# Ten of the 48 evictions of the heads' projections by ScalarE alone, with an identity product in PSUM

**Trace summary.** How to read it: one execution, slowest core, us unless ns; L and a number is a source line. 1 busy time by engine, 2 the same in 40 slices (tenths; PEclk the granted TensorE clock), 3 DMA queues, 4 the chain that set the end, 5 groups by cost and what they waited for, 6 DMA issues and landing times.

```text
span 634.9 us, 16313 instructions
## 1 busy us (share of the span) xinstructions
PE 562.7 (89%) x5394; PEld 289.0 (46%) x5394; DVE 518.2 (82%) x1136; ACT 340.1 (54%) x675; POOL 249.3 (39%) x456
## 2 busy tenths in 40 slices
PE   4899899968878799967999999999999779996997
PEld 2444588725644255533444343333433325553443
DVE  6798886877889778848899999999999786766896
ACT  3878776555545333434555565555655463343654
POOL 3475010301772168872344443444334100234452
PEclk9999999987998799979999999999999899997999
DMA  8600200240000000002566656666666000001110
GB/s 316 214 2 2 69 3 2 40 117 2 4 2 0 2 2 3 3 1 69 155 179 176 175 170 162 180 181 169 163 173 182 4 2 2 2 3 31 38 50 33
DMA packets 34912, 48.89 MB, mean 77 GB/s; under 512 B 6756, under 2 KB 26800, under 8 KB 34472
## 3 DMA queue, kind: packets, MB, share of 16 engines
q1 hardware_dynamic: 34424, 47.40, 26.4%
q10 hardware_dynamic: 432, 0.73, 0.3%
HBM read 47.29 MB, written 0.82 MB: 76 GB/s over the span
## 4 chain that ended last, share of the span: by engine, by line
PE 44%; DVE 41%; ACT 6%; issue 4%; POOL 3%; DMA 1%; DVEq 0%; ACTq 0%; POOLq 0%
PE PS L228 29%; DVE PS L1115 9%; DVE SHARED L1264 5%; DVE SHARED L1789 4%; DVE PS L1128 3%; PE PS L2021 2%; ACT SHARED L1093 2%; PE PS L2027 2%; DVE MB L1915 2%; ACT SHARED L1064 2%; PE PS L1893 2%; DVE REC L2035 1%; DVE PS L1915 1%; DVE STAT L394 1%; DVE XN L410 1%
## 5 line engine op out<-in xcount | busy, mean ns | idle before, releaser
L1093 ACT ACTIVATE SHARED<-PS 128x512 f16<-128x512 f32 x96 | 57.1, 597 | 71.8 <-DVE PS L1128 68.2
L228 PE MATMUL PS<-XH,UH 128*128 128x512 f16 x232 | 89.9, 387 | 6.2 <-DVE PS L1115 3.4
L228 PE MATMUL PS<-XL,UH 128*128 128x512 f16 x232 | 89.5, 386 | 0.0
L228 PE MATMUL PS<-XH,UL 128*128 128x512 f16 x232 | 89.4, 385 | 0.0
L2002 ACT ACTIVATE SHARED<-PS 128x512 f32<-128x512 f32 x96 | 52.2, 595 | 64.9 <-PE PS L228 49.7
L228 PE MATMUL PS<-SHARED,DNH 128*128 128x512 f16 x232 | 69.9, 383 | 4.6 <-DVE SHARED L1264 3.7
L1264 DVE TENSOR_TENSOR SHARED<-PS,SHARED 128x512 f16<-128x512 f32 x96 | 62.0, 686 | 6.8 <-ACT SHARED L1093 3.4
L1064 ACT ACTIVATE SHARED<-PS 128x512 f32<-128x512 f32 x96 | 57.2, 597 | 17.4 <-PE PS L228 15.0
L1022 POOL CAST DNH<-DF 128x128 f16<-128x128 f32 x58 | 19.0, 327 | 117.2 <-DMA DF<-in_down 100.7
L1128 DVE TENSOR_TENSOR PS<-PS,SHARED 128x512 f32<-128x512 f32 x92 | 59.7, 694 | 3.8
L1115 DVE TENSOR_TENSOR PS<-SHARED,PS 128x1024 f32<-128x1024 f32 x46 | 56.5, 1229 | 6.7 <-PE PS L228 0.7
(11 more groups left out here) (345 smaller groups left out, 1275.5 us busy)
## 6 DMA issues: line engine op xcount, KB each, us to landing
SHARED<-w_rows_dram SPq DMA_DIRECT2D x31, 384.0 KB, 3.6
SHARED<-w_rows_dram SPq DMA_DIRECT2D x30, 256.0 KB, 3.8
UF<-in_up SPq DMA_DIRECT2D x58, 128.0 KB, 3.4
SHARED<-w_rows_dram SPq DMA_DIRECT2D x31, 128.0 KB, 2.7
DF<-in_down SPq DMA_DIRECT2D x58, 64.0 KB, 3.0
V<-in_up SPq DMA_DIRECT2D x2, 1024.0 KB, 9.1
SHARED<-in_down SPq DMA_DIRECT2D x4, 512.0 KB
SHARED<-t_values_dram SPq DMA_DIRECT2D x2, 1024.0 KB, 10.5
```

Of the source, the lines that this page charges most:

```text
L228: last = pe.matmul(dst, l, r, start=start and i == 0, stop=stop and i == len(pairs) - 1)
L1093: act.activation(HHI[:, u, hf, :], bank(4 + hf) if m == 1 else HF[:, hf, :], ACT.Copy).then_inc(sem("e_high"), 1)
```

**Timings so far.**

| | before |
|---|---|
| median of 3 runs | 635.67 us (635.35 to 637.15) |
| the profiled execution: its own time / its span | 636.67 us / 634.9 us |
| mean granted clock of TensorE | 0.962 |
| busy: TensorE, VectorE, ScalarE, GpSimd | 562.7 (89%), 518.2 (82%), 340.1 (54%), 249.3 us (39%) |
| chain that ended last: TensorE, VectorE, ScalarE | 44%, 41%, 6% |
| L1789, evictions on VectorE, x48 | 33.5 us |
| L1782, TLO on ScalarE, x48 | 35.2 us |

**Reference program.**

```python
def attention(x, ctx):                       # layers 1, 2, 3
    q = split_heads(layernorm(x) @ wq + bq)
    k = split_heads(ctx @ wk + bk)
    v = split_heads(ctx @ wv + bv)
    p = softmax(q @ k.T / sqrt(8) + mask_or_bias)
    return merge_heads(p @ v) @ wo + bo
x = x + tanh(g_xattn[l]) * attention(x, ctx)
x = x + tanh(g_ffn[l]) * feed_forward[l](layernorm(x))
```

**Patch.** For jobs 0, 1 and 12 of heads 0 and 2 and jobs 0 to 3 of head 1, ScalarE writes TLO with the sign turned, TensorE adds it to the bank by a product with the fp16 identity, and a second pass of ScalarE adds the bias and writes the result to KU or QU. VectorE no longer evicts these ten. The identity products and second passes stand at the places that the diff shows in head_pe, head_act and att_pe. LOM and LOB get two more columns for the turned sign, and the semaphore counts follow.

```diff
+        OWN = ((0, 1, 12), (0, 1, 2, 3), (0, 1, 12))
+        K0, K1, Q0, Q1 = (list(range(i, i + 4)) for i in (0, 4, 8, 12))
+        JOBS = (K0 + ["f0", "f1", "v0", "v1"] + K1 + Q0 + [12, 13, "f12", 14, 15],
+                K0 + ["f0", "f1", "v0", "f2", "f3"] + K1 + ["v1"] + Q0 + Q1,
+                K0 + ["f0", "f1", "v0", "v1"] + K1 + Q0 + [12, 13, "f12", 14, 15])
+        DONE = [sum(len(j) for j in JOBS[:a]) for a in range(3)]
+        HIGH = [sum(16 + len(o) for o in OWN[:a]) for a in range(3)]
+        LOW = [sum(16 - len(o) for o in OWN[:a]) for a in range(3)]
...
+        def evicted(eng, a, n):
+            low = [e for e in range(n) if e not in OWN[a]]
+            own = [e for e in range(n) if e in OWN[a]]
+            if low:
+                eng.wait_ge(sem("p_lo"), LOW[a] + len(low))
+            if own:
+                eng.wait_ge(sem("p_hi"), proj_high(a, f"f{own[-1]}"))
...
+        def proj_off_pe(pe, a, e):
+            pe.wait_ge(sem("p_hi"), proj_high(a, e))
+            pe.matmul(proj_bank(a, "kq", e), EYEH[:], TLO[:, e % 4, :], start=False, stop=True, skip_group_check=True)\
+                .then_inc(sem("p_done"), 1)
+        def proj_own_act(act, a, e):
+            act.wait_ge(sem("p_done"), proj_done(a, f"f{e}"))
+            c, i, g = proj_place(e)
+            dst = (KU if c == "k" else QU)[:, g, 4 * i:4 * i + 4, :].rearrange("p b s -> p (b s)")
+            act.activation(dst, proj_bank(a, "kq", e), ACT.Identity, bias=BQK[:, a, "qk".index(c), g:g + 1])\
+                .then_inc(sem("p_hi"), 1)
...
-                    act.wait_ge(sem("p_lo"), 16 * a + e - 3)
-                k = "qk".index(c)
+                    evicted(act, a, e - 3)
+                k = "qk".index(c) + (2 if e in OWN[a] else 0)
                 act.activation(TLO[:, e % 4, :], bk, ACT.Identity, bias=LOB[:, a, k, g:g + 1],
...
             for e in (2, 3):
                 proj_pe(pe, a, "k", e)
+            for e in (0, 1):
+                proj_off_pe(pe, a, e)
             proj_pe(pe, a, "v", 0)
-            if a != 1:
+            if a == 1:
+                for e in (2, 3):
+                    proj_off_pe(pe, a, e)
+            else:
                 proj_pe(pe, a, "v", 1)
             turn_pe(pe, TURN[a], NORM[a], (0,), TURN_AT)
...
         def head_act(act, a):
             for e in range(4):
                 proj_act(act, a, "k", e)
+            for e in (0, 1):
+                proj_own_act(act, a, e)
             proj_act(act, a, "v", 0)
-            if a != 1:
+            if a == 1:
+                for e in (2, 3):
+                    proj_own_act(act, a, e)
+            else:
                 proj_act(act, a, "v", 1)
             turn_act(act, TURN[a], (0,), TURN_AT)
...
             for e in range(10 if a == 1 else 6, 16):
                 proj_act(act, a, "kq", e)
+                if e == 13 and a != 1:
+                    proj_own_act(act, a, 12)
         def head_dve(dve, a):
@@ -1849,24 +1896,19 @@
                     moe_x_dve(dve, a // 2, i)
                     half_stats_dve(dve, k, i)
                 half_apply_dve(dve, k, 0)
-                for e in (0, 1):
-                    proj_dve(dve, a, e)
+                proj_dve(dve, a, 2)
                 half_apply_dve(dve, k, 1)
+                proj_dve(dve, a, 3)
                 turn_dve(dve, TURN[a], (0,), TURN_AT)
-                for e in (2, 3, 4):
-                    proj_dve(dve, a, e)
+                proj_dve(dve, a, 4)
                 turn_dve(dve, TURN[a], (1,), TURN_AT)
-                for e in range(5, 13):
+                for e in range(5, 12):
                     proj_dve(dve, a, e)
             else:
                 quant_front_dve(dve, 1)
-                proj_dve(dve, a, 0)
                 half_apply_dve(dve, k, 0)
                 quant_round_dve(dve, 1)
-                proj_dve(dve, a, 1)
                 turn_dve(dve, TURN[a], (0,), TURN_AT)
-                for e in (2, 3):
-                    proj_dve(dve, a, e)
...
             proj_pe(pe, a, "q", 13)
+            if a != 1:
+                proj_off_pe(pe, a, 12)
             att_rows(pe, a, 0, 1)
             proj_pe(pe, a, "q", 14)
             att_max_pe(pe, a, 0, 0)
             proj_pe(pe, a, "q", 15)
             att_rows(pe, a, 1, 0)
```

More of the change, by code:

```diff
@@ L105, in gated_mix_program @@
         WRH, WRL = sb("WRH", [128, 8, 128], fp16), sb("WRL", [128, 8, 128], fp16)
-        BQK, LOB = sb("BQK", [128, 3, 2, 4]), sb("LOB", [128, 3, 2, 4])
-        LOM = sb("LOM", [128, 2])
+        BQK, LOB = sb("BQK", [128, 3, 2, 4]), sb("LOB", [128, 3, 4, 4])
+        LOM = sb("LOM", [128, 4])
         V32 = sb("V32", [128, NB, NH, 32])
@@ L250, in sp_loads @@
                 ("tri", TRI, t["tri"]), ("step", STEP, t["step"]), ("slot", SLOT, t["slot"]), ("b1", B1[:], t["b1"]),
-                ("sele", SELE[:], t["sele"]), ("b2", B2F[:], t["b2"]), ("bqk", BQK[:], t["bqk"]), ("lom", LOM[:], t["lom"]),
+                ("sele", SELE[:], t["sele"]), ("b2", B2F[:], t["b2"]), ("bqk", BQK[:], t["bqk"]), ("lom", LOM[:, 0:2], t["lom"]),
                 ("brow", BF[:], t["brow"]), ("one8", ONE8[:], t["one8"]), ("rb", RB[:], t["rel"]), ("oh", OH[:], t["onehot"]),
@@ L369, in late_dve @@
                     dve.tensor_scalar(BQK[:, a, 0, :], BQK[:, a, 0, :], DH ** -0.5, None, ALU.mult).then_inc(sem("scaled"), 1)
-                dve.wait_ge(sem("scaled"), 2)
-                for i in range(2):
-                    dve.tensor_scalar(LOB[:, :, i, :], BQK[:, :, i, :], LOM[:, i:i + 1], None, ALU.mult).then_inc(sem("scaled"), 1)
+                dve.tensor_scalar(LOM[:, 2:4], LOM[:, 0:2], -1.0, None, ALU.mult).then_inc(sem("scaled"), 1)
+                dve.wait_ge(sem("scaled"), 3)
+                for i in range(4):
+                    dve.tensor_scalar(LOB[:, :, i, :], BQK[:, :, i % 2, :], LOM[:, i:i + 1], None, ALU.mult).then_inc(sem("scaled"), 1)
             if k == 3:
@@ L1703, in gated_mix_program, with proj_done, proj_high @@
         ATT = (dict(nm=1, masks=3, at=0), dict(nm=3, masks=4, at=3 * NB), dict(nm=1, masks=3, at=7 * NB))
[L1704 to L1711, removed]
+        OWN = ((0, 1, 12), (0, 1, 2, 3), (0, 1, 12))
[6 more added lines that the diff above has]
+        LOW = [sum(16 - len(o) for o in OWN[:a]) for a in range(3)]
+        def proj_done(a, job):
+            return DONE[a] + JOBS[a].index(job) + 1
+        def proj_high(a, job):
+            jobs = [j for j in JOBS[a] if j not in ("v0", "v1")]
+            return HIGH[a] + jobs.index(job) + 1
+        def evicted(eng, a, n):
[5 more added lines that the diff above has]
+                eng.wait_ge(sem("p_hi"), proj_high(a, f"f{own[-1]}"))
         def proj_bank(a, c, e):
@@ L1717, in proj_bank, with proj_place @@
             return bank(((6, 7, 2, 3), (2, 3, 6, 7), (2, 3, 6, 7))[a][e % 4] if e < 12 else (2, 3, 5, 7)[e - 12])
-        def proj_place(a, c, e):
-            c, i, g = ("v", e, 0) if c == "v" else ("kkqq"[e // 4], e // 4 % 2, e % 4)
-            return PROJ * a + JOBS[a % 2].index((c, i, g)) + 1, c, i, g
+        def proj_place(e):
+            return "kkqq"[e // 4], e // 4 % 2, e % 4
         def threefold(eng, a):
             if a:
-                eng.wait_ge(sem("p_done"), PROJ * a)
+                eng.wait_ge(sem("p_done"), DONE[a])
             for dst, src in ((WRH, WH), (WRL, WL)):
@@ L1732, in proj_pe @@
         def proj_pe(pe, a, kind, e):
-            done, c, i, g = proj_place(a, kind, e)
+            c, i, g = ("v", e, 0) if kind == "v" else proj_place(e)
             dst = proj_bank(a, kind, e)
-            if done == PROJ * a + 1:
+            if kind != "v" and e == 0:
                 pe.wait_ge(sem("threefold"), 2 * a + 2)
@@ L1752, in proj_pe @@
                 if 4 <= e < 12:
-                    pe.wait_ge(sem("p_lo"), 16 * a + e - 3)
+                    evicted(pe, a, e - 3)
                 if e == 14:
@@ L1756, in proj_pe @@
                 elif e >= 12:
-                    pe.wait_ge(sem("p_lo"), 16 * a + ((11, 12, None, 10) if a == 0 else (9, 10, None, 12))[e - 12])
+                    evicted(pe, a, ((11, 12, None, 10) if a == 0 else (9, 10, None, 12))[e - 12])
                 if c == "q":
@@ L1764, in proj_pe @@
             last.then_inc(sem("p_done"), 1)
+        def proj_off_pe(pe, a, e):
[8 more added lines that the diff above has]
+                .then_inc(sem("p_hi"), 1)
         def proj_act(act, a, kind, e):
-            done, c, i, g = proj_place(a, kind, e)
+            c, i, g = ("v", e, 0) if kind == "v" else proj_place(e)
             bk = proj_bank(a, kind, e)
-            act.wait_ge(sem("p_done"), done)
+            act.wait_ge(sem("p_done"), proj_done(a, f"v{e}" if kind == "v" else e))
             if c == "v":
@@ L1777, in proj_act @@
                 if e == 0 and a == 0:
-                    act.wait_ge(sem("scaled"), 4)
+                    act.wait_ge(sem("scaled"), 7)
                 if e >= 4:
```

(14 more changed lines are left out.)

**After the run.** The kernel needs nearly the same time, 0.46% less.

| | before | after |
|---|---|---|
| median of 22 runs each | 637.75 us (633.83 to 641.58) | 635.19 us (629.52 to 637.12) |
| ratio after / before | | 0.9954 (95%: 0.9936 to 0.9972) |
| the profiled execution: its own time / its span | 636.67 / 634.9 us | 635.85 / 633.3 us |
| mean granted clock of that execution | 0.962 | 0.965 |

The kernel became faster by 0.46%, which at 637.75 us is 2.9 us (1.8 to 4.1); the two medians as they stand differ by 2.6 us. Both kernels spread by some 8 us from run to run, so a part worth half a microsecond is read from the traces, stage by stage, and not from a median.

What follows compares the result with a forecast made beforehand. VectorE was taken to bound the kernel where the change acts. Head 0's 1.9, head 1's 0.8 and head 2's 1.1 us sum to 3.8 us, so 635.67 becomes about 631.9 us; range 630.3 to 634.9 us.

Steps and rivals of the forecast that it cites:

- Where the change acts, VectorE bounds the kernel: In each head's projections VectorE runs residual, norm, low halves and 16 evictions nearly without a gap; the others wait for it.
- Most of those fall into stretches where both wait, so I count nothing for them: ScalarE's ten added passes (0.78 us for a present one) and TensorE's ten matmuls of 0.38 us were counted as costing nothing.
- term of head 0's first jobs: Head 0, evictions 0 and 1: 1.33 us leave VectorE, of which 1.0 us was counted as gain.
- only some 0.5 us can be had before it: Head 0: the norm's second half waits for GpSimd's standard deviation, so only some 0.5 us can be gained ahead of it.
- Jobs 0 and 1 of head 2: Head 2, first two evictions leaving VectorE: a gain of 1.1 us.
- Job 12 of head 0: VectorE's 1.07 us wait for ScalarE and its 0.75 us go ahead of the first maxima; 0.9 of 1.8 us counted.
- job 13 holds them: Head 0: the maxima move up but job 13 then holds them, so 0.9 us of the 1.8 us was counted.
- Job 12 of head 2: Head 2: this eviction lay beside the row products, so removing it gives nothing.
- Head 1: Four evictions, 2.8 us, leave; only job 0, ahead of the rounding, pulls the quantized product forward: 0.8 us gain.

**Why the prediction was nearly right, and where it was not.**

The forecast was 631.9 us from 635.67, 3.8 us less. The measured ratio of 0.9954 is 2.9 us less (1.8 to 4.1) at the level of 637.75 us; at the level of the forecast it is 632.7 us. The direction and the main mechanism held; one term of the sum was more than twice too large. The main cause of the gain is VectorE's queue: ten evictions of some 0.7 us left it at places where it ran almost without a gap. This is shown by a run: with ten stand-ins of the same size put back into VectorE's stream, the other evictions back in their old order, and all else of the change kept, the kernel took 637.18 us, a ratio of 1.0004 (0.9982 to 1.0025) to the kernel before.

Times below are of pieces of the traces, between the starts of two instructions of VectorE that both kernels have. Job is the name for one projection with its eviction. Point by point:

- "Where the change acts, VectorE bounds the kernel": in the kernel before this was so in all heads. In head 0 it stopped being so once 0.4 us was gone, since TensorE was nearly as full there. The chain of the kernel before runs through VectorE alone around the two evictions (start us, us, what):

```profile
122.90 1.03 DVE XN L410 x4
123.93 1.32 DVE SHARED L1789 x2
125.25 0.73 DVE XN L410 x3
```

- "Most of those fall into stretches where both wait, so I count nothing for them", of ScalarE's ten passes and TensorE's ten matmuls: this is the step that failed, for the matmuls of jobs 0 and 1 in head 0, and it made the term of head 0's first jobs too large: 1.0 us forecast, 0.39 us measured (9.62 to 9.23 us from the first residual to the second low half of x). In head 0 the products of the values carry bias products too, and TensorE had no wait between them and the transposes of the normed x: in the kernel before the transposes started at 124.57 us, though their input was written by 123.93 us. The two identity products stand ahead of both. They moved the transposes from 5.42 to 5.86 us behind the first residual, and with them the high halves on ScalarE and the low halves on VectorE. The forecast had looked at another limit, GpSimd's deviation ahead of the second half of the norm ("only some 0.5 us can be had before it"), and that was right: this norm started 0.43 us earlier in heads 0 and 2 alike (6.02 to 5.59 us behind the residual). Up to the second low half of x head 2 gained another 0.66 us behind it, head 0 nothing. The chain of waits of the kernel after shows the identity products (L1790) on it:

```profile
118.36 2.62 PE PS L228 x24
120.98 0.43 PE PS L1790 x2
121.41 3.79 PE PS L228 x40
125.20 0.58 PE PS L461 x4
125.78 1.31 PE PS L228 x6
...
127.81 0.60 ACT XH L467
...
128.50 0.69 DVE XL L473
129.19 3.96 DVE SHARED L1824 x6
```

  With the bias products left out of both kernels the same piece went from 9.62 to 8.52 us, a gain of 1.10 us, in one trace of each.
- Jobs 0 and 1 of head 2, where the values have no bias and TensorE waited 0.58 us ahead of the transposes: 1.1 us forecast, 1.09 us measured (9.62 to 8.53 us).
- Job 12 of head 0: 0.9 us forecast, 1.14 us measured to the first maxima (7.02 to 5.88 us from the second low half), which now wait 0.58 us for the row products. The second pair of maxima came only 0.75 us earlier (8.87 to 8.12 us). The forecast had said that job 13 holds them, and its eviction, which stands between the two pairs, now waits for ScalarE:

```profile
135.95 0.75 DVE L1824 SCALAR_TENSOR_TENSOR SHARED<-PS,BQK,SHARED 128x512 f16<-128x512 f32 x1 [0.27 <-ACT SHARED L1817]
```

  With job 12 alone changed the first of these pieces was 5.88 us too and the whole kernel took 635.68 us against 636.93 us, a ratio of 0.9985 (0.9967 to 1.0004). How much of it reaches the end is not settled by that. Job 12 of head 2: nothing forecast, and 0.01 us measured with job 12 alone changed (6.30 to 6.29 us).
- Head 1: four evictions of 2.8 us in all leave, of which 0.8 us was forecast to count, because the residual stands right behind the quantized product. Measured: 0.67 us (9.97 to 9.30 us from the last residual of head 0 to the quantized one), and VectorE now waits 1.48 us for that product. So a queue relieved ahead of a fixed arrival gave only what pulled the arrival forward.
- Not foreseen: 0.57 us more in the last layer (55.83 to 56.40 us from the last norm to the end), told in the last section. It goes with the place at which the granted clock rose, and that it belongs to the change is not shown. It stands in the traces of all three kernels that take the first jobs of every head from VectorE, and in none of the five others, those with the stand-ins and with job 12 alone among them.

The pieces that the change touches gave 3.29 us, of which job 13 takes some 0.4 us back right behind, and against which stand the 0.57 us of the last layer. The 2.9 us of the measured ratio lies near this, but its interval of 1.8 to 4.1 us is too wide to say which of these reach the end. The rest of the two profiled executions differs with the granted clock.

The clock is the open part. Over their runs its mean was 0.966 in the kernel before and 0.970 with the first eight jobs alone, whose ratio is worth 3.2 us where its trace shows 2.1 us saved in the pieces. Over the 35 runs of the kernel before, a straight line through times and clocks falls by 0.3 us for each 0.001 of clock; by that estimate the 0.004 is 1.2 us, about what lies between the two. The kernel after had a mean of 0.969 in its 22 runs, and the 0.966 is from another session, so a part of its 2.9 us, an estimated 0.9 us by the same line, may go with the clock too. It does not come from TensorE having more to do: the kernel before with ten more matmuls, by a zero matrix, had 0.966 and took 638.32 us against 636.93 us. Whether shorter waits for VectorE raise it a little, or this is chance, is not settled.

**What to carry to other kernels.**

Before crediting time taken off a saturated engine, look what stands next on each engine that takes the work over: a matmul of 0.2 to 0.4 us ahead of transposes that start with no idle time is on the path, while the same matmul with 0.6 us of idle behind it is free. Work moved off a queue ahead of an arrival from another engine is worth only what pulls that arrival forward. A clean test of whether an engine's queue was the limit is a stand-in of equal length that nothing waits for; and where run-to-run clock changes are larger than the effect, pieces between landmarks of two traces tell more than the median, where the clock is the same in both: the first piece of head 0 took 9.62 us in three traces at a clock of 1.00, but 10.35 us in one at 0.84.

**What the runs showed of the hardware.**

A small cast on VectorE took 0.19 us or 0.68 us, depending on what GpSimd had just begun. The kernel before, timeline around the router's weights in the last layer:

```profile
587.86 0.19 DVE L973 CAST CW<-SHARED 128x64 f16<-128x64 f32 x1
...
588.57 0.40 POOL L1013 CAST UH<-UF 128x256 f16<-128x256 f32 x1 [4.05 <-PE PS L228]
589.05 0.67 POOL L1015 TENSOR_TENSOR UL<-UF,UH 128x256 f16<-128x256 f32 x1
```

The kernel after:

```profile
585.20 0.45 POOL L1014 CAST UH<-UF 128x256 f16<-128x256 f32 x1 [2.84 <-PE PS L228]
...
585.73 0.67 POOL L1016 TENSOR_TENSOR UL<-UF,UH 128x256 f16<-128x256 f32 x1
585.76 0.68 DVE L974 CAST CW<-SHARED 128x64 f16<-128x64 f32 x1
586.48 0.23 DVE L975 TENSOR_TENSOR CW<-SHARED,CW 128x64 f16<-128x64 f32 x1
```

The up products ended earlier against the router in the trace after, since the granted clock rose again at 583.5 us and not at 588.2 us. GpSimd, which waited for them, then split its weights 0.03 us ahead of the cast, and the cast ended with the split. It is so in all eight traces: 0.68 us in the three in which GpSimd's subtraction began 0.03 us before it (the kernel after, the one with the first eight jobs alone, and the kernel after without the bias products), 0.19 to 0.20 us in the five in which it did not. The Trainium skill, "SBUF — State Buffer", Who interferes with whom, says that the two engines share one pair of ports, and that when VectorE runs in one of its 2-port modes, which a cast can enter, the one which issues first holds the pair for its whole instruction while the other is fully blocked; by that rule, which the trace agrees with, the cast should end just after GpSimd's 0.67 us, and it did, at 586.44 us against 586.40 us.

One identity product of 128 x 512 cost 0.379 us as a row but two of them took only 0.43 us on the chain, some 0.22 us each. ScalarE's pass with a bias alone took 0.683 us, its pass with bias and scale operands 0.776 us.
